# A table hands out the attention's fillers

**Trace summary.** How to read it: one execution, slowest core, us unless ns; L and a number is a source line. 1 busy time by engine, 2 the same in 40 slices (tenths; PEclk the granted TensorE clock), 3 DMA queues, 4 the chain that set the end, 5 groups by cost and what they waited for, 6 DMA issues and landing times.

```text
span 1998.5 us, 57178 instructions
## 1 busy us (share of the span) xinstructions
PE 1661.4 (83%) x23504; PEld 932.3 (47%) x23504; DVE 1146.0 (57%) x2646; ACT 1058.4 (53%) x1967; POOL 522.0 (26%) x410
## 2 busy tenths in 40 slices
PE   2426989998478998898899889989988998898887
PEld 1211222322344565456556545645565565456445
DVE  5853544453346665656665665566666566656644
ACT  1214888887034545465455446454635645565454
POOL 0000000000233423342333234233323423342330
PEclk8556999999679999999998999999999999999998
DMA  2013333332455535544654465355446435644540
GB/s 66 31 43 109 111 129 118 128 124 85 132 159 187 154 103 160 179 128 125 192 155 115 141 186 144 100 177 175 121 145 188 137 107 158 188 121 137 188 128 21
DMA packets 244845, 264.54 MB, mean 132 GB/s; under 512 B 116352, under 2 KB 191744, under 8 KB 244480
## 3 DMA queue, kind: packets, MB, share of 16 engines
q1 hardware_dynamic: 244608, 261.14, 43.2%
HBM read 134.98 MB, written 92.54 MB: 114 GB/s over the span
## 4 chain that ended last, share of the span: by engine, by line
PE 57%; DVE 11%; ACT 3%; issue 3%; POOL 1%; DMA 0%; SPq 0%; DVEq 0%; ACTq 0%; POOLq 0%
PE p_up L1395 14%; PE p_gap L1306 11%; PE p_gap L1351 8%; PE p_down L1376 7%; PE p_gap L1330 7%; PE p_gap L1289 5%; DVE std L1133 4%; PE p_gap L1407 3%; DVE pT L1192 2%; PE p_gap L1363 2%; ACT hid L1110 1%; DVE pr L1218 1%; DVE raw_sin L1150 1%; DVE raw L1149 1%; ACT pr L1099 1%
## 5 line engine op out<-in xcount | busy, mean ns | idle before, releaser
L1110 ACT ACTIVATE hid<-p_up,cols 128x160 f32<-128x160 f32 (+31 forms) x512 | 331.1, 697 | 628.9 <-PE p_up L1395 628.1
L1075 POOL TENSOR_TENSOR pr<-xa,ker_mask 128x32 f32<-128x32 f32 (+31 forms) x256 | 335.5, 1313 | 813.6 <-DMA xa<-s_scratch 461.1
L1133 DVE TENSOR_SCALAR std<-p_gap 128x512 f32<-128x512 f32 (+1 forms) x352 | 211.5, 638 | 155.2 <-PE p_gap L1306 153.2
L521 ACT ACTIVATE e_hid<-e_phid,b1c 128x1024 f32<-128x1024 f32 x256 | 265.9, 1114 | 62.4 <-PE e_phid L613 62.3
L1306 PE MATMUL p_gap<-kk,raw 64*128 64x384 f32 (+3 forms) x1024 | 249.9, 493 | 54.2 <-DVE std L1133 34.8
L1192 DVE COPY pT<-p_gap 128x512 f32<-128x512 f32 x320 | 212.3, 682 | 119.3 <-PE p_gap L1330 118.8
L1099 ACT ACTIVATE pr<-pr,nmx 128x80 f32<-128x80 f32 (+31 forms) x512 | 256.2, 502 | 7.9 <-DVE nmx L1218 7.2
L1218 DVE CUSTOM_DVE_ANT_0 pr<-p_down,pr 128x80 f32<-128x80 f32 (+31 forms) x512 | 200.6, 429 | 92.7 <-PE p_down L1376 90.2
L1330 PE MATMUL p_gap<-a_ident,pr 128*128 128x128 f32 x1280 | 189.5, 285 | 31.9 <-DVE std L1133 26.8
L1330 PEld LDWEIGHTS p_gap<-a_ident,pr 128*128 128x128 f32 x1280 | 138.1, 143 | 145.7 <-issue 93.4
L1395 PE MATMUL p_up<-ker_rows,w_up 32*64 32x16 f32 (+31 forms) x4096 | 182.6, 413 | 12.4 <-ACT hid L1110 11.9
(11 more groups left out here) (98 smaller groups left out, 1638.6 us busy)
## 6 DMA issues: line engine op xcount, KB each, us to landing
s_scratch<-std SPq DMA_DIRECT2D x112, 512.0 KB, 2.9
gs<-gT_scratch SPq DMA_DIRECT2D x128, 256.0 KB
rot<-raw_sin SPq DMA_DIRECT2D x256, 128.0 KB
s_scratch<-std SPq DMA_DIRECT2D x64, 384.0 KB, 3.0
rsb<-r_scratch SPq DMA_DIRECT2D x128, 128.0 KB, 3.6
xa<-s_scratch SPq DMA_DIRECT2D x8, 512.0 KB, 3.9
xa<-s_scratch SPq DMA_DIRECT2D x8, 496.0 KB, 4.8
xa<-s_scratch SPq DMA_DIRECT2D x8, 480.0 KB, 4.2
```

Source lines behind the costliest of these rows:

```text
L521: nc.scalar.activation(hid[:, j % AB], p_hid[:, j % HB], ACT.Gelu, bias=b1c[:, ep:ep + 1])\
L1075: nc.gpsimd.tensor_tensor(pr[:, 2 * s:2 * s + 2, w], xa[:, s % RING, :, wx], ker_mask[:, :, wx], ALU.add)\
L1110: nc.scalar.activation(hid[:, t // 2 % 2, two, 0:n_keys], p_up[:, two, 0:n_keys], ACT.Gelu, bias=cols[:, 3:4]).then_inc(gelu_done, 1)
L1133: nc.vector.tensor_scalar(std[:, slot, 0:2 * heads * n].rearrange("p (i r n) -> p r i n", r=2, n=n)[:, r], p_gap[:, bank, 0:heads * n].rea ...
```

**Timings so far.**

| | before |
|---|---|
| median of 3 runs | 2009.59 us (2006.55 to 2010.01) |
| the profiled execution's own time | 2000.32 us |
| its span | 1998.5 us |
| granted TensorE clock, mean share of full speed | 0.938 |
| busy: TensorE matmuls | 1661.4 us (83%) |
| busy: TensorE weight loads | 932.3 us (47%) |
| busy: VectorE | 1146.0 us (57%) |
| busy: ScalarE | 1058.4 us (53%) |
| busy: GpSimd | 522.0 us (26%) |

**Reference program.**

```python
def _forward(x, w_qkv, w_o, log_p, log_a, w1, b1, w2, b2):
    q, k, v = (qkv[0], qkv[1], qkv[2])            # of x @ w_qkv, by heads
    q = _apply_rope(q, cos, sin)
    k = _apply_rope(k, cos, sin)
    scores = jnp.einsum('bhid,bhjd->bhij', q, k) * scale
    kerple = -p * jnp.log1p(a * dist[None])
    ...
    combined = jnp.concatenate([attn_t, kerple_t], axis=-1)      # 16 + 16 values of every (i, j)
    hdn = jax.nn.gelu(jnp.dot(combined, w1) + b1, approximate=False)
    refined = jnp.dot(hdn, w2) + b2
    ...
    scores = scores + kerple[None] + refined
    scores = jnp.where(causal[None, None], scores, -jnp.inf)
    weights = jax.nn.softmax(scores, axis=-1)
    out = jnp.einsum('bhij,bhjd->bhid', weights, v)
    ...
    return jnp.dot(out, w_o)
```

**Patch.** The rule that placed the fillers (`beside`) is replaced by a table, `PLAN[ib][s]`, with two places a step, one before `down` and one behind it. Pairs of scores, which stood in steps 0 to 3 at most, are spread over up to six steps (0 to 4 in blocks 1 and 2, with the numbers of the next block's pairs). Projections stand in steps 3 to 6, the transposes of a block's second half of weights (t1) in steps 0 to 4 of the next block, those of the first half (t0) in steps 5 to 7. On SyncE the rotations move to steps 5 to 7, the store of the first half's inverse sums from step 6 to 7, and the output's store from 6 to 7. VectorE takes the reciprocal ahead of the step's first evictions. `hand_out` numbers the banks in the order of the table; there are still two (GAPS), and no word of the table has the mark `*`, so the second kind of bank (`side_bank`) is never used.

```diff
+GAPS = 2
+ROTATE_AT = (5, 6, 5, 6)
 ROPE_AT = (5, 6, 6, 6)
+SUMS_AT = (6, 2)
+R_STORE_AT = (7, 2)
+R_LOAD_AT = (7, 3)
+Y_AT = 7
 N_PAIRS = (2, 4, 8, 8)
-SC_AT = {2: ((0, 2), (1, 0)),
-         4: ((0, 2), (1, 0), (1, 1), (1, 2)),
-         8: ((0, 2), (0, 2), (1, 0), (1, 1), (1, 2), (2, 0), (2, 1), (3, 0))}
+PLAN = (
+    (("sc:0", "pv0 t1:0"),
+     ("t1:1 t1:2", "sc:1 t1:3 t1:4"),
+     ("", "sc:2 t1:5 t1:6"),
+     ("r1 sc:3", ""),
+     ("t1:7 qk:0", "pv1 qk:2"),
+     ("v:0", "qk:1 qk:3"),
+     ("o t0:0", "r0"),
+     ("v:1 t0:1", "")),
+    (("sc:0 sc:1", ""),
+     ("sc:2 sc:3 sc:4", ""),
+     ("sc:5 pv0 r1", "t1:0 v:1"),
+     ("sc:6", ""),
+     ("sc:7 t1:1 qk:0 pv1", "qk:2"),
+     ("qk:1 qk:3", "o t0:0"),
+     ("t0:1 t0:2", ""),
+     ("r0 v:0 t0:3", "")),
+    (("sc:0 sc:1", "pv0 v:1 sc:2"),
+     ("", "sc:3"),
+     ("t1:0 t1:1 t1:2 t1:3 r1", "sc:4"),
+     ("sc:5", ""),
+     ("sc:6", "sc:7"),
+     ("qk:0 pv1 qk:2 v:0", "t0:0 qk:1"),
+     ("t0:1", "t0:2 qk:3"),
+     ("t0:3 t0:4", "r0 o t0:5")),
+    (("sc:0", "pv0 v:0 v:1 t1:0 t1:1"),
+     ("t1:2", "sc:1"),
+     ("r1 t1:3", ""),
+     ("qk:0 t1:4", ""),
+     ("t1:5", "pv1 qk:2"),
+     ("t0:0 o t0:1 qk:1 t0:2", "qk:3"),
+     ("t0:3 t0:4", "r0 t0:5"),
+     ("t0:6 t0:7", "")),
+)
...
+        def fillers(ib, s, place, first, more, more2):
+
+            for word in PLAN[ib][s][place].split():
+                kind, _, k = word.rstrip("*").partition(":")
+                if (kind == "sc" and not more) or (kind == "qk" and not more2):
+                    continue
+                if kind in ("t1", "r1", "pv0", "pv1", "o") and first:
+                    continue
+                yield kind, int(k or 0), word.endswith("*")
...
+        def gap_bank(key):
+            k = used["gap"]
+            used["gap"] = k + 1
+            banks[key] = Bank(p_gap[:, k % GAPS, :], gap_fill, gap_read, k + 1, k + 1 + GAPS, gap_read, k + 1)
...
                 for s in range(STEPS):
                     up(s)
                     fill(s, 0)
-                    fill(s, 1)
                     if s:
                         down(b, ib, s - 1)
                     elif not first:
                         down(*before(b, ib), STEPS - 1)
-                    fill(s, 2)
+                    fill(s, 1)
...
                 for s in range(STEPS):
+                    if s == SUMS_AT[1] and not first:
+                        inverse_sums(*before(b, ib), 1)
+                    if s == SUMS_AT[0]:
+                        inverse_sums(b, ib, 0)
                     read(s, 0)
-                    if s == 2 and not first:
-                        inverse_sums(*before(b, ib), 1)
-                    if s == 6:
-                        inverse_sums(b, ib, 0)
-                    read(s, 1)
```

More of the change, by code:

```diff
@@ L739, in attention @@
         p_down = ps("p_down", [P, 2, L])
-        p_gap = ps("p_gap", [P, 2, L])
+        p_gap = ps("p_gap", [P, GAPS, L])
         wqkv_loaded = sem("wqkv_loaded")
@@ L777, in attention @@
         N_CONST = 3 + 2 + 1 + 1
[L778 to L823, removed]
@@ L839, in attention @@
-        assert PER_BATCH % 2 == 0
+        Bank = namedtuple("Bank", "ps fill read full empty free_sem free")
+        def fillers(ib, s, place, first, more, more2):
[6 more added lines that the diff above has]
+                yield kind, int(k or 0), word.endswith("*")
@@ new lines, in attention, with side_bank @@
+        banks, side_before = {}, {}
+        used = {"gap": 0, "side": 0}
+        def gap_bank(key):
+            k = used["gap"]
+            used["gap"] = k + 1
+            banks[key] = Bank(p_gap[:, k % GAPS, :], gap_fill, gap_read, k + 1, k + 1 + GAPS, gap_read, k + 1)
+        def side_bank(key, bank, gelus):
+            k = used["side"]
+            used["side"] = k + 1
+            banks[key] = Bank(p_up[:, bank, :], side_fill, side_read, k + 1, k + 1, gelu_done, gelus + bank // 2 + 1)
@@ new lines, in hand_out @@
+        def hand_out():
+            for j in QK:
+                gap_bank((0, -2, "qk", j, 0))
+            for j in range(N_PAIRS[0]):
+                for r in range(2):
+                    gap_bank((0, -1, "sc", j, r))
+            for j in QK:
+                gap_bank((0, -1, "qk", j, 0))
+            for b in range(B):
+                for ib in range(QB):
+                    for s in range(STEPS):
+                        side_before[b, ib, s] = used["side"]
+                        bank = 0
+                        for place in range(2):
+                            for kind, k, side in fillers(ib, s, place, *flags(b, ib)):
+                                two = 2 if kind == "sc" else 1
+                                bank = -(-bank // two) * two
+                                for r in range(two):
+                                    key = (b, ib, kind, k, r)
+                                    if side:
+                                        assert place == 1 and bank < ROW_GROUPS
+                                        side_bank(key, bank, 64 * b + (16 * ib + 2 * s) + 2)
+                                        bank += 1
+                                    else:
+                                        gap_bank(key)
+            for kind, n in (("pv0", 1), ("r1", 1), ("t1", 2 * QB), ("pv1", 1), ("o", 1)):
+                for k in range(n):
+                    gap_bank((B - 1, QB, kind, k, 0))
@@ L841, in over_batches, with at @@
+        def at(b, ib, kind, k=0, r=0):
+            return banks[b, ib, kind, k, r]
         def over_batches(step):
@@ L844, in over_batches, with flags @@
                 for ib in range(QB):
-                    step(b, ib, b == B - 1)
-        def flags(b, ib, last):
+                    step(b, ib)
+        def flags(b, ib):
+            last = b == B - 1
             return is_first(b, ib), not (last and ib == QB - 1), not (last and ib >= QB - 2)
@@ L855, in is_first @@
         def is_first(b, ib):
-            return isinstance(b, int) and b == 0 and ib == 0
+            return b == 0 and ib == 0
         def ahead(b, ib, m):
@@ L921, in rotate, with wait_read @@
                     sp.dma_start(rot[to:to + 32, half], raw_sin[fr:fr + 32, half]).then_inc(rot_loaded[half], 16)
+            def wait_read(bank):
+                sp.wait_ge(bank.read, bank.empty)
             for half in range(2):
-                sp.wait_ge(gap_read, 2 * half + 2 + 2)
+                wait_read(at(0, -2, "qk", 2 + half))
                 rotate(half)
@@ L962, in _ @@
             for half in range(2):
-                sp.wait_ge(gap_read, PROLOGUE - 2 + 2 * half + 2)
+                wait_read(at(0, -1, "qk", 2 + half))
                 rotate(half)
@@ L972, in store, with store_inverse @@
                     return
-                sp.wait_ge(gap_read, unit(b, ib, "o")[0] + 1 + 2)
+                wait_read(at(b, ib, "o"))
                 rows = out_rows[b, ib - 1] if ib else out_rows[b - 1, QB - 1]
                 sp.dma_start(rows, y[:]).then_inc(y_stored, 16)
-            def store_inverse(b, ib, at):
-                n = 8 * b + (2 * ib + at[1])
-                sp.wait_ge(gap_read, at[0] + 1 + 2)
+            def store_inverse(b, ib, G, rows):
+                n = 8 * b + (2 * ib + G)
+                wait_read(rows)
                 sp.wait_ge(r_loaded, 32 * n + 32)
@@ L995, in _, with step @@
             sp.sem_inc(r_loaded, 32)
-            def step(b, ib, last):
-                first, more, more2 = flags(b, ib, last)
+            def step(b, ib):
+                first, more, more2 = flags(b, ib)
                 for k in range(STEPS):
@@ L1005, in step @@
                         load(*ahead(b, ib, 1), k + 2 - STEPS)
-                    for place in range(3):
-                        for kind, j in beside(ib, k, place, first, more, more2):
+                    for place in range(2):
+                        for kind, j, _ in fillers(ib, k, place, first, more, more2):
                             if kind == "sc":
-                                sp.wait_ge(gap_read, unit(b, ib, "sc", j)[0] + 2 + 2)
+                                for r in range(2):
+                                    wait_read(at(b, ib, "sc", j, r))
                                 store_scores(*ahead(b, ib, 1), j)
@@ L1013, in step @@
                         sp.dma_start(xT[:, ibn, :], xnT_dram[bn, :, ibn * P:(ibn + 1) * P]).then_inc(xT_loaded[ibn], 16)
[L1014 to L1021, removed]
+                    if k == R_STORE_AT[1] and not first:
+                        store_inverse(*before(b, ib), 1, at(b, ib, "r1"))
+                    if k == R_LOAD_AT[1] and not first:
+                        load_inverse(*before(b, ib), 1, at(b, ib, "pv0"))
+                    if k == R_STORE_AT[0]:
+                        store_inverse(b, ib, 0, at(b, ib, "r0"))
+                    if k == R_LOAD_AT[0]:
+                        load_inverse(b, ib, 0, None if first else at(b, ib, "pv1"))
                     for half in range(2):
```

(126 more changed lines are left out.)

123 lines of the change are left out of this document (54 added, 69 removed).

**Estimate beforehand.** TensorE was taken to bound the attention stage. Savings of 28, 14 and 22 us make 64, with 17 taken back: 47 less, 1963 us, between 1930 and 2012 in 8 cases of 10.

**Outcome.** Run time went down by 3.6%.

| | before | after |
|---|---|---|
| median | 2008.07 us (1998.94 to 2010.01, 4 runs) | 1933.70 us (1927.62 to 1939.73, 4 runs) |
| ratio of the mean times, 95% interval | | 0.9638 (0.9595 to 0.9681) |
| profiled execution's own time, span | 2000.32, 1998.5 us | 1939.73, 1937.9 us |
| granted TensorE clock | 0.938 | 0.931 |
| busy: TensorE matmuls | 1661.4 us | 1650.8 us |

The change saves 74 us; all engines have the same work. The two profiled executions differ by 60.6 us only, because the stages ahead of the attention, which the change doesn't touch, took 11 us longer in that of the changed kernel: its first `up` starts at 559.21 us, that of before at 548.25. The attention itself, from there to the end of the span, went from 1450.3 to 1378.7 us, 71.6 less.

The account below looks back on a forecast made before the run.

Parts of the forecast that it names:

- TensorE is the bound, the fillers' waits are the stake.: Attention stage: TensorE is busy for 161 of a batch's 179 us; the other 18 or so are short stops before fillers.
- Of the 70 us of waits for score evictions some 28 go, because network matmuls lie between the pairs.: Attention fillers directly behind a score pair: about 18 places per batch become 11; some 28 of 70.0 us go.
- Three stretched pairs a batch, 14 us.: A second score pair right behind a first takes 1.72 us against 1.11; three a batch, 14 us go.
- Of the wait for the reciprocal 22 us go.: Reciprocal asked for ahead of the step's evictions, its transpose later: about 22 of TensorE's 26.6 us of wait go.
- I take back 17 us.: Later projections, rotations, store; less filler in block 1, up may wait for Gelu: 17 us back, 2 a batch.
- The way to the other side: Step 7's queue rotates only after inverse sums; TensorE waits 3 us in 32 blocks: 96 us more, 2042 us; slower 0.20.

**Why the prediction held, and where its parts did not.**

Predicted were 1963 us, between 1930 and 2012; measured 1933.7. The side was right and the size two thirds of what came: 47 us forecast, 74 measured, close to the lower end of the range. Each gain came out larger than forecast or wasn't in the sum (41 us for 28, 22 for 14, 23 for 22, 14 for nothing), against 23 us taken back for 17 and some 7 us of small new waits.

**The cause.** TensorE bounds the attention, and the change takes out short stops ahead of its fillers: in the attention TensorE's idle time fell from 158.4 to 108.7 us, and its matmuls took 22 us less, together 72 of the 74 us. More than half of what went in waits are those of a filler directly behind a pair of scores, which needs a bank that VectorE has still to empty: the kernel before has 16 such places a batch, the table has 8, and these waits went from 123 to 60, or 80.5 to 39.4 us. The wait for the reciprocal went from 26.6 to 3.4 us, those for the evictions of projections from 15.7 to 1.3; the wait for the Gelu took 18.6 back. The granted clock of the stage was 0.98 in both profiled executions, so the clock has no visible part in the sum. No single part of the change makes it. Spreading the scores alone over the steps, on the kernel before (block 0's projections and rotations moved behind them), gave 2002 us against 2008 (ratio of the means 0.9987, interval 0.9961 to 1.0013); moving the inverse sums alone gave 16 us; both together 41; and the last 33 came with the order of the remaining fillers, together with the later rotations and output's store on SyncE.

**TensorE is the bound, the fillers' waits are the stake.** Right: work on the other engines is the same, and 50 of the 72 us went with TensorE's stops.

**"Of the 70 us of waits for score evictions some 28 go, because network matmuls lie between the pairs."** The mechanism held, the count was off: of fillers directly behind a pair I had counted 18 a batch before and 11 after, where the two orders have 16 and 8. These waits went from 70.0 to 33.3 us, 37 less, and with the smaller ones of the same kind from 80.5 to 39.4, 41 less. The runs bear the count out. With the sums alone moved there were still 16 places, 124 waits and 81.5 us; with the scores alone spread 13 places, 109 waits and 71.3 us; with both 13 places, 104 waits and 68.1 us; in the changed kernel 8 places, 60 waits and 39.4 us, at 0.65 us a wait in each of them. Spreading the pairs does little by itself because transposes, products and other pairs still follow one directly; they have to move as well. In block 1 the table keeps five of its six places, and these waits stayed (25.6 to 27.0 us).

**"Three stretched pairs a batch, 14 us."** Near in size, but not where it was read off. In block 2 a second pair still takes 1.72 us, and the matmuls of the scores computed there (64x512) took 641 ns each before and after. In blocks 0 and 1 the matmuls did get shorter: at full clock about 34.4 us a batch instead of 35.3 in block 0, and 32.6 to 33.0 instead of 33.9 in block 1, which would be about 15 us over eight batches. Of the 22 us that all matmuls took less the rest is not taken apart. The clock doesn't explain it as a whole: stretches at low clock moved from block 0 (five batches, then one) to block 1 (one, then four), and block 1 as a whole took 4.7 us more.

**"Of the wait for the reciprocal 22 us go."** As a wait, right: 26.6 to 3.4 us. As time it depends on the rest: with the sums alone moved 16 us, in the finished order 37 (putting them back, with the store's place kept, gave 1971 us).

**Not in the sum:** the waits for evictions of projections (raw_sin), 15.7 us, went to 1.3. In the kernel before, products and transposes stood behind two projections in a row; in the table, products stand directly behind one at most. With scores and sums moved but the projections left in a row, 14.6 us of it remained.

**"I take back 17 us."** Near in size: `up` waits 18.6 us more for the Gelu (11.4 to 30.0), and transposes 4.2 us for the exponentials. The place was wrong in the main: the wait for the Gelu was expected in block 1, where over the whole attention it grew by 5.4 us; in the other three blocks it grew by 15.3.

**The way to the other side** was that the queue rotates only behind the inverse sums, so that rope, masked scores and logits come late, 2042 us. The lateness is there: GpSimd's wait for the rotation rose from 100.7 to 398.6 us. It costs TensorE little. In blocks 0 and 2 the table rotates both halves ahead of the store, and two runs showed what else matters. The scores of block 1 stand ahead of `down`, so that their eviction isn't behind the late logits: with all scores put back into their old places the kernel took 2039 us, and nearly half of the loss lay in block 1. And the store of the first half's sums was moved behind the first rotation: with the old order of the sums and the store in step 6 the changed kernel took 2083 us, with the store in step 7 1971.

What stays open is how the last 33 us divide among projections, values, products, transposes and the moves on SyncE; these were not made one by one.

**What to carry to other kernels.**

Where fillers of one engine take turns in two banks, count for each of them what stands between it and the eviction that it needs, whatever its kind: spreading the pairs alone took away 3 of 16 such places and no measurable time, the whole table 8. A part of a schedule is worth something only with the others in place: here parts worth 0, 16 and 41 us added belong to a change of 74, and taking one out cost 37, 105 or 149. Before an early piece is made late, look at the in-order queue it shares: one store ahead of a rotation was worth 111 us.

**What the hardware showed.**

A short stop can cost more behind it than in itself. With the scores put back, TensorE stood for 2.73 us in block 1 and was busy for 0.68 of 3 us; within these 3 us the granted clock fell to 0.50, the lower of its two levels (1.2 of 2.4 GHz), and stayed there for about 14 us, in most of which TensorE was busy; the block's matmuls took 38.3 us where they took 32.6 in the changed kernel at full clock. The Trainium skill says in "TensorE: Matmul & The Clock Gate", section "What's actually happening", that the gate passes half or all of the pulses by how busy the engine has lately been; the two levels agree with these rows, 0.50 and 1.00.

It isn't the same in each batch: in the changed kernel, block 1 took 36.63 us at 1.00 in one batch and 40.54 at 0.87 in the next, with the same instructions. What decides it there these runs don't show.
